# Unpadded queries in the attention scores, and moved waits at the stage seams, in an eight-core transformer block kernel

## What was changed

Queries are stored without padding: one GpSimd product instead of two, a transpose of 512 columns instead of 1024, and score matmuls over the 64 rows of a head, which start at row 0 or 64. Unused tiles (QZGAP, QBGAP) keep the addresses of the others. In the front part tile 11 gets a buffer of its own (HT), and the loads of tables and of the first two transposed inputs of attention 0 are issued two tiles later. In the first feed-forward block of each layer, three of the four ZN tiles are made by ScalarE and one by VectorE instead of GpSimd, with statistics taken up to a head later or a head earlier, and the first turning of ZN one head later. The second half of tile 2's rotation comes after the first head's copy. The transposed input of tile 2 of layer 1 is loaded before the last store of layer 0 instead of after it, and YL two loads one tile earlier.

```diff
--- before.py
+++ after.py
@@ -279,7 +279,8 @@
                 self.WOF = asb("WOF", [128, 4, D], BF16)
                 self.KR = asb("KR", [128, 4, RING, 128], BF16)
                 self.VR = asb("VR", [128, RING, HEADS, DH + 1], BF16)
-                self.QZ = asb("QZ", [128, 3, HEADS, 128], BF16)
+                self.QZ = asb("QZ", [128, 3, HEADS // 2, 128], BF16)
+                asb("QZGAP", [128, 3, HEADS // 2, 128], BF16)
                 self.PRB = asb("PRB", [128, 3, 640], BF16)
                 self.PTB = asb("PTB", [128, 3, 640], BF16)
                 self.OF = asb("OF", [128, 2, 4, 128], BF16)
@@ -293,7 +294,8 @@
                 self.QC = asb("QC", [128, 2, 1024], F32)
                 self.SQ = asb("SQ", [128, 1024], F32)
                 self.SX = asb("SX", [128, 2, 16, 2], F32)
-                self.QB = asb("QB", [128, 2, 1024], BF16)
+                self.QB = asb("QB", [128, 2, 512], BF16)
+                asb("QBGAP", [128, 2, 512], BF16)
                 self.KB = asb("KB", [128, 2, 512], BF16)
                 asb("HQGAP", [128, 4 * D - 128], BF16)
                 self.HQ = asb("HQ", [128, 2, CH, 128], BF16)
@@ -388,6 +390,8 @@
             return PO[:, 0:1024]
 
         def zb(g):
+            if g == 11:
+                return HT[:].rearrange("p k d -> p (k d)").bitcast(F32)
             if g < 12:
                 return Z[:, g % 2, :]
             return WR[:, 2 * (g - 12):2 * (g - 12) + 2, :].rearrange(
@@ -587,14 +591,15 @@
             else:
                 pe.wait_ge(act_done.sem, act_done.at("qc", l, g, 1 - g))
             S = R.score(g)
+            hr = slice(64 * (h % 2), 64 * (h % 2) + 64)
             i0 = 0
             while i0 < len(ch):
                 i1 = i0 + 1
                 while i1 < len(ch) and ch[i1][0] == ch[i1 - 1][0] + 1 and i1 != 4:
                     i1 += 1
                 masked = [m for m in range(i0, i1) if ch[m][1]]
-                i = pe.matmul(S[:, 128 * i0:128 * i1], R.QZ[:, n % 3, h, :],
-                              R.KR[:, h // 2, ch[i0][0]:ch[i0][0] + i1 - i0, :],
+                i = pe.matmul(S[:, 128 * i0:128 * i1], R.QZ[hr, n % 3, h // 2, :],
+                              R.KR[hr, h // 2, ch[i0][0]:ch[i0][0] + i1 - i0, :],
                               start=True, stop=not masked)
                 for m in masked:
                     i = pe.matmul(S[:, 128 * m:128 * m + 128], cbf("ident"),
@@ -668,7 +673,7 @@
                 fill_pe(pe, l, g, 0)
                 if g + 2 < 8 * NT:
                     score_pe(pe, l, g + 2)
-                if g == 8 * NT - 7:
+                if g == 8 * NT - 6:
                     zt_pe(pe, l, 0, 0)
                 fill_pe(pe, l, g, 1)
                 if g % 8 == OTHEAD and g > 8:
@@ -686,6 +691,8 @@
 
         def zt_pe(pe, l, fb, p):
             R = F[l]
+            if fb == 0 and p:
+                taken_yl(pe, l, 0, 2)
             taken_yl(pe, l, fb, 2 * p + 1)
             for half in range(2):
                 if fb == 0 and p == 0:
@@ -799,6 +806,8 @@
                 v.wait_ge(act_done.sem, act_done.at("r2", g))
                 if g >= 12:
                     v.wait_ge(pe_done.sem, pe_done.at("r", NPS - 1, 1))
+                elif g == 11:
+                    v.wait_ge(pe_done.sem, pe_done.at("tr", NT - 1))
                 elif g >= 2:
                     v.wait_ge(act_done.sem, act_done.at("y0", g - 2))
                     y0_landed(v, g - 2)
@@ -1110,32 +1119,34 @@
                 rope_v(v, l, n, 0)
                 ss_v(v, l, n, 1)
                 sf_v(v, l, n)
-                rope_v(v, l, n, 1)
+                if n < 2:
+                    rope_v(v, l, n, 1)
             max_v(v, l, 0)
             max_v(v, l, 1)
             for g in range(8 * NT):
                 n, h = g // 8, g % 8
                 pt_v(v, l, g)
-                if h == 0 and n >= 2:
+                if g == 0:
+                    rope_v(v, l, 2, 1)
+                elif h == 0 and n >= 2:
                     ya_v(v, l, n - 2, 1)
                 elif h == 1 and n:
                     rc_v(v, l, n - 1)
-                elif h in (2, 3) and n >= NT - 2:
-                    zh_v(v, l, n + 2 - NT, 0, h - 2)
-                elif h in (4, 5) and n >= NT - 2:
-                    if h == 4:
-                        za_v(v, l, n + 2 - NT, 0)
-                    zh_v(v, l, n + 2 - NT, 1, h - 4)
-                elif h in (3, 5) and n + 3 < NT:
+                if n >= NT - 2 and 0 <= h - (n + 3 - NT) <= 4:
+                    q = h - (n + 3 - NT)
+                    if q in (2, 4):
+                        za_v(v, l, n + 2 - NT, q // 2 - 1)
+                    if q < 4:
+                        zh_v(v, l, n + 2 - NT, q // 2, q % 2)
+                if h in (3, 5) and n + 3 < NT:
                     ss_v(v, l, n + 3, h // 2 - 1)
                 elif h == 6 and n + 3 < NT:
                     sf_v(v, l, n + 3)
-                elif h == 6 and n >= NT - 2:
-                    za_v(v, l, n + 2 - NT, 1)
                 elif h == 7 and n:
                     ya_v(v, l, n - 1, 0)
                 if g + 2 < 8 * NT:
                     max_v(v, l, g + 2)
+            zn0_v(v, l)
             rc_v(v, l, NT - 1)
             ya_v(v, l, NT - 2, 1)
             hb_v(v, l)
@@ -1170,11 +1181,17 @@
                 v.wait_ge(yl_in[l][k], 32 * (2 * fb + p + 1))
                 lnstat_v(v, R, R.YL[:, k, :], k, "zv", l, fb, 2 * p + k)
 
+        def zn0_v(v, l):
+            R = F[l]
+            v.wait_ge(act_done.sem, act_done.at("zr", l, 0, 1))
+            v.tensor_scalar(R.ZN[:, 2, :], R.YL[:, 0, :], R.MV[:, 0, 0:1], R.MV[:, 0, 2:3],
+                            ALU.subtract, ALU.mult
+                            ).then_inc(dve_done.sem, dve_done.tick("zn", l, 0, 2))
+
         def zn_v(v, l, fb, p):
             R = F[l]
             v.wait_ge(act_done.sem, act_done.at("zr", l, fb, p))
-            if fb:
-                v.wait_ge(pe_done.sem, pe_done.at("zt", l, fb - 1, p, 1))
+            v.wait_ge(pe_done.sem, pe_done.at("zt", l, fb - 1, p, 1))
             for k in range(2):
                 v.wait_ge(dve_done.sem, dve_done.n)
                 v.tensor_scalar(R.ZN[:, 2 * p + k, :], R.YL[:, k, :],
@@ -1490,12 +1507,17 @@
                         vr_s2(s, l, n + 3)
                     elif h == 7:
                         rn_s(s, l, n + 3)
-                elif n >= NT - 2 and h == 7:
+                elif n >= NT - 2 and h == n + 8 - NT:
                     p = n + 2 - NT
                     rstd_s(s, F[l], 0, 2, dve_done.at("zv", l, 0, 2 * p + 1),
                            "zr", l, 0, p)
+                elif n == NT - 2 and h == 7:
+                    zn_s(s, l, 0, 0)
+                elif n == NT - 1 and h == 0:
+                    zn_s(s, l, 0, 1)
                 elif n == NT - 1 and h in (2, 3, 4, 6):
                     hb_s(s, l, 0, 0, (h // 4,), range(2) if h in (2, 4) else range(2, 4))
+            zn_s(s, l, 1, 1)
             oc_s(s, l, 8 * NT - 1)
             hb_s(s, l, 0, 1, (0,))
             of_s(s, l, NT - 1)
@@ -1508,6 +1530,13 @@
             s.wait_ge(act_done.sem, act_done.n)
             s.activation(R.MV[:, k:k + w, 2:3], R.MV[:, k:k + w, 2:3], AF.Exp,
                          scale=-0.5).then_inc(act_done.sem, act_done.tick(*name))
+
+        def zn_s(s, l, p, k):
+            R = F[l]
+            s.wait_ge(pool_done.sem, pool_done.at("nm", l, p, k))
+            s.activation(R.ZN[:, 2 * p + k, :], R.YL[:, k, :], AF.Identity,
+                         bias=R.MV[:, k, 3:4], scale=R.MV[:, k, 2:3]
+                         ).then_inc(act_done.sem, act_done.tick("zn", l, 0, 2 * p + k))
 
         def hb_s(s, l, fb, p, halves=(0, 1), ccs=range(4)):
             R = F[l]
@@ -1696,10 +1725,6 @@
                       else pool_done.at("ai", NPS - 1))
             g.memset(R.SX[:, :, :, 1:2], 1e-24
                      ).then_inc(pool_done.sem, pool_done.tick("sx", l))
-            for p in range(2):
-                g.memset(R.QB[:, p, :], 0.0
-                         ).then_inc(pool_done.sem, pool_done.tick("qz", l, p))
-                g.wait_ge(pool_done.sem, pool_done.at("qz", l, p))
 
         def v1_g(g, l):
             g.memset(A[l].VR[:, :, :, DH:DH + 1], 1.0
@@ -1762,13 +1787,10 @@
             turned_qk(g, l, n, 1)
             if n >= 2:
                 g.wait_ge(qk_in[l][p], 32 * (n // 2))
-            for e in range(2):
-                g.tensor_tensor(
-                    R.QB[:, p, :].rearrange("p (i e d) -> p i e d", i=4, e=4)[:, :, 3 * e, :],
-                    R.T1[:, p, 0:512].rearrange("p (i e d) -> p i e d", i=4, e=2)[:, :, e, :],
-                    R.RN[:, n % 4, 0:8].rearrange("p (i e) -> p i e", e=2)[:, :, e:e + 1]
-                    .to_broadcast([128, 4, 64]),
-                    ALU.mult).then_inc(pool_done.sem, pool_done.tick())
+            g.tensor_tensor(R.QB[:, p, :].rearrange("p (h d) -> p h d", h=8),
```

(31 more changed lines are left out.)

## What the kernel has to compute

```python
# per batch row: x [2048, 1024]
x = x + _layernorm(rwkv(_layernorm(x)))        # W_k, W_v, W_r, a scan over time, W_o
x = x + _layernorm(ffn_stack(_layernorm(x)))   # two layers, each:

def _layer(x, wqkv, qs, ksc, wo, lg, lb, w1, b1, w2, b2):
    h = shift_token(x)                         # half of the channels come from the token before
    q, k, v = split(h @ wqkv)                  # 8 heads of 64
    q = l2norm(q) * qs; k = l2norm(k) * ksc
    q, k = rotary_xpos(q, k)
    o = local_attention(q, k, v)               # window of 512 keys back, causal, softmax
    x = x + o @ wo
    h = layernorm(shift_token(x)) * lg + lb
    a, g = split(h @ w1 + b1)                  # 1024 -> 2 x 2730
    return x + (a * gelu(g)) @ w2 + b2
```

## Baseline

| what | value |
|---|---|
| time, median of 3 | 1921.88 us (1921.29 to 1924.37) |
| the profiled execution | 1923.82 us, span of its slowest core 1921.9 us |
| spans of the cores | 1904.5 to 1921.9 us |
| TensorE busy | 1682.4 us (88%) |
| VectorE, ScalarE, GpSimd busy | 1046.0, 879.2, 583.7 us |
| chain that ended last | TensorE 68%, ScalarE 9%, issue 9%, VectorE 8%, GpSimd 3%, DMA 3% |
| 560 to 670 us (attention 0, full windows) | TensorE busy 103.28 of 110 us, granted clock 1.00, DMA share 0.92 |
| 670 to 721 us (end of attention 0) | TensorE busy 29.38 of 51 us, granted clock 0.83 |

### Its profile

The page is one execution under the profiler, slowest core; times in us unless marked ns, Lnnn a source line. Parts: engine busy times, 40 slices in busy tenths (PEclk is TensorE's granted clock), DMA queues, the critical chain, the costliest instruction groups (busy, mean ns, idle before and its releaser), DMA issues.

```text
span 1921.9 us, 32187 instructions; the slowest of 8 cores (1904.5 to 1921.9 us)
## 1 busy us (share of the span) xinstructions
PE 1682.4 (88%) x9904; PEld 822.7 (43%) x9904; DVE 1046.0 (54%) x1656; ACT 879.2 (46%) x1615; POOL 583.7 (30%) x650
## 2 busy tenths in 40 slices
PE   2848686777999959999999998899978999999997
PEld 1323232323566534444444443455643444444443
DVE  6979787856788852323323223688872342424323
ACT  5787878745677642222222111677752222222210
POOL 2212111124878541010201002887724030110302
PEclk9878677867899989999999999999988999999999
DMA  9501221296799839430503146499868631220301
GB/s 193 107 22 44 70 84 61 80 216 166 126 153 177 162 104 197 104 92 1 154 1 102 42 86 133 114 164 178 154 156 158 116 111 39 77 77 34 110 1 66
DMA packets 163259, 203.34 MB, mean 106 GB/s; under 512 B 91666, under 2 KB 104466, under 8 KB 163092
## 3 DMA queue, kind: packets, MB, share of 16 engines
q1 hardware_dynamic: 129556, 141.94, 27.5%
q0 software_dynamic: 33536, 59.35, 20.0%
HBM read 176.70 MB, written 54.54 MB: 120 GB/s over the span
## 4 chain that ended last, share of the span: by engine, by line
PE 68%; ACT 9%; issue 9%; DVE 8%; POOL 3%; DMA 3%; ACTq 0%; DVEq 0%; SPq 0%; POOLq 0%
PE bg_l L728 16%; PE by_l L757 16%; PE ba_l L728 15%; PE psa_l L569 6%; PE psa_l L596 3%; PE psa_l L609 2%; PE psa_l L641 2%; PE pr L456 2%; DVE MX_l L1076 2%; PE pk L456 1%; PE psa_l L618 1%; DMA y<-Z 1%; PE psa_l L600 1%; POOL ZN_l L1821 1%; ACT XR L1284 1%
## 5 line engine op out<-in xcount | busy, mean ns | idle before, releaser
L1212 DVE SCALAR_TENSOR_TENSOR HACT_l<-ba_l,SMW,GE_l 128x512 bf16<-128x512 f32 x168 | 126.1, 751 | 420.9 <-PE ba_l L728 401.1
L728 PE MATMUL bg_l<-HB_l,W1G_l 128*128 128x512 bf16 x1408 | 333.0, 379 | 0.0
L1540 ACT ACTIVATE GE_l<-bg_l,SMW 128x512 bf16<-128x512 f32 (+1 forms) x176 | 121.2, 689 | 448.9 <-PE bg_l L728 415.0
L728 PE MATMUL ba_l<-HB_l,W1G_l 128*128 128x512 bf16 x1344 | 317.5, 379 | 0.0
L757 PE MATMUL by_l<-W2P_l,HACT_l 128*128 128x512 bf16 x1408 | 307.3, 379 | 0.0
L1841 POOL TENSOR_TENSOR YS_l<-YS_l,B2B_l 128x1024 f32<-128x1024 f32 x32 | 75.0, 2344 | 612.4 <-DMA YS_l<-yb 374.2
L569 PE MATMUL psa_l<-WQKV_l,HQ_l 128*128 128x512 bf16 x768 | 234.5, 405 | 17.2 <-DMA HQ_l<-y 8.0
L1076 DVE TENSOR_REDUCE MX_l<-psa_l 128x1 f32<-128x640 f32 (+4 forms) x256 | 188.7, 738 | 46.9 <-PE psa_l L600 39.6
L1449 ACT ACTIVATE PRB_l<-psa_l,MX_l 128x640 bf16<-128x640 f32 (+4 forms) x256 | 187.4, 733 | 52.1 <-DVE MX_l L1076 41.7
L728 PEld LDWEIGHTS bg_l<-HB_l,W1G_l 128*128 128x128 bf16 x1408 | 137.9, 98 | 166.9 <-issue 2.1
L757 PEld LDWEIGHTS by_l<-W2P_l,HACT_l 128*128 128x128 bf16 x1408 | 137.2, 98 | 163.3
(11 more groups left out here) (163 smaller groups left out, 2456.2 us busy)
## 6 DMA issues: line engine op xcount, KB each, us to landing
W1G_l<-w1i POOLq DMA_DIRECT2D x10, 2048.0 KB, 21.6
YR_l<-ya SPq DMA_DIRECT2D x32, 512.0 KB, 5.1
yb<-YR_l SPq DMA_DIRECT2D x32, 512.0 KB, 5.7
YL_l<-yb SPq DMA_DIRECT2D x64, 256.0 KB, 4.4
YS_l<-yb SPq DMA_DIRECT2D x32, 512.0 KB, 3.4
W2P_l<-w2p POOLq DMA_DIRECT2D x10, 1024.0 KB, 48.0
ya<-YS_l SPq DMA_DIRECT2D x16, 512.0 KB, 2.7
out<-YS_l SPq DMA_DIRECT2D x16, 512.0 KB, 3.7
```

The lines of the kernel that those rows point to most:

```text
L728: i = pe.matmul(bank[:], R.W1G[j // 4][:, kc, s_ % 8 * 128: s_ % 8 * 128 + 128], R.HB[:, kc, :], start=(kc == 0), stop=(kc == CH - 1))
L1212: v.scalar_tensor_tensor(R.HACT[pr, j, :], (R.BG if last else R.BA)[jp][pr, :], smw(f"b1i{l}")[pr, 2 * j:2 * j + 1], R.GE[pr, jp, :], ALU. ...
L1540: s.activation(R.GE[po, jp, :], R.BG[jp][pi, :], AF.Gelu, bias=smw(f"b1i{l}")[pi, bc:bc + 1]).then_inc(act_done.sem, act_done.tick("gelu", ...
```

## Measured

Run time went up by 1.7%.

| kernel | median us | range of its runs | ratio to the kernel before, 95% interval |
|---|---|---|---|
| before | 1921.62 | 1921.29 to 1924.37 | |
| changed | 1958.78 | 1949.48 to 1959.25, and 2212.34 | 1.0174 [1.0137, 1.0211] |

The changed kernel is slower by 37 us, where 37 us less was forecast.

The account below looks back on a forecast made before the run. The prediction took TensorE to bound the attention stages in full windows, with time moving only at the seams: 10 + 22 + 5 = 37 us, from 1921.9 to 1885 us, range 1870 to 1904.

Parts of the forecast that it names:

- the unpadded queries give TensorE nothing, a score matmul streams the same columns over 64 rows as over 128: Attention stages in full windows: score matmuls stream the same columns over 64 rows, so their 116.6 us stay.
- The premise about columns: Score matmuls: one streams the same columns over 64 rows as over 128.
- The strongest case on the other side: Scores: each 128/64-row switch exposes a 98 ns weight load; 256 heads, two switches each, cost 50 us, 1935 us; slower 0.04.
- The step on the seams: Front part's end, attention ends and start of attention 1: the time moves there, 37 us gained in sum.
- End of the front part: VectorE's waits of 14.54 us before tile 11 and 2.39 us before tile 12 both go; counted as 10 us.
- The two attentions with their ends: End of each attention: ZN off GpSimd gains 5 us for the first pair, 6 for the last; 11 us a layer.
- Start of attention 1: Tile 2's transposed input, 11.33 us on the chain, loads sooner and hides; VectorE's rotations then bound, so 5 us.
- The step that GpSimd and the transposes are off the path: Attention stages in full windows: GpSimd and the transposes lie off the path that TensorE bounds; no gain counted.

## Review

### Why the prediction was wrong

**Main cause.** The changed kernel is 37 us slower because its score matmuls use 64 rows of TensorE's array and the matmuls around them 128, and each change between the two costs TensorE about 0.107 us. A mask step, a 128-row matmul of 128 columns, took 0.06 us between 128-row scores and 0.16 us between 64-row ones. In a head of the full windows the order is score, mask, score, mask: four changes. With 192 such heads and 64 heads of two changes there are 896 of them, 96 us of TensorE time. The changed kernel also moved waits at the stage seams, which gained 33 us, and so the net loss is 37 us. With everything else of the change kept and only the queries padded again, the kernel took 1888.75 us in place of 1958.78. With nothing changed but the row slice of the score operands, the kernel before went from 1922.72 to 1986.02 us. With the masks moved behind the scores, so that 384 changes fell away, the changed kernel took 1914.61 us, with the same matmuls.

**The step that failed: "the unpadded queries give TensorE nothing, a score matmul streams the same columns over 64 rows as over 128".** It held the score matmuls' busy time at 116.6 us; it became 142.5 us, and the masks were slowed with them. The premise about columns stands: two 64-row matmuls of 128 columns one behind the other took 0.21 us, which is one change and twice the 0.053 us of before. What was left out, and so put at nothing, is the passage from one form to the other. The timeline before could not show it, as it has no 64-row matmul. The Trainium skill, "TensorEngine Tiling (Array Packing)", section Key Properties, states it: changing the tiling mode, "not just tile", drains TensorE. The runs agree that a change costs time, 0.107 us; whether a drain is what takes it, they do not show.

**The strongest case on the other side was this very mechanism, with a chance of 0.04.** It was priced at two changes a head and the 98 ns of a weight load, 50 us. The price of one change was near. The number was not: the diff shows that masks, made by a 128-row identity, stand between the scores, so there are four changes in three heads of four. 896 x 0.107 us is 96 us, nearly twice that. Reading the order of matmuls in the function that issues the scores would have given it, and a mechanism that nothing in the profile spoke against deserved more than a chance of 0.04.

**Why 96 us of TensorE time cost only 60 to 70 us.** TensorE had idle time that absorbed some. Both attention stages together, from the turning of the first head's exponentials to the first feed-forward product, each column the median of the eight cores of one profile, in us:

| kernel | time | TensorE busy | TensorE idle |
|---|---|---|---|
| before | 502.9 | 431.7 | 68.5 |
| before, scores over 64 rows | 563.9 | 515.7 | 47.7 |
| changed, queries padded again | 475.5 | 427.8 | 49.6 |
| changed, masks behind the scores | 503.7 | 468.2 | 33.4 |
| changed | 544.8 | 515.0 | 31.1 |

Between the kernel with the queries padded again and the changed one TensorE's busy time grew by 87 us and its idle time shrank by 19. The first 512 changes (masks behind the scores) took 16 us out of the idle time and lengthened the stages by 28 us, 0.055 us each; the last 11 of the 55 us counted for them were not traced. The next 384 found only 2 us more to take and cost 41 us, 0.107 us each, the full price.

Part of the growth may be the clock. In attention 0 the mean granted clock was 0.98 with the queries padded again and 0.93 in the changed kernel, in attention 1 it was 0.96 and 0.95. That is some 37 us more at the lower of the two levels, an estimate of at most 18 us lost; why the clock was lower was not looked into. The loss does not hang on it. In the stretch from 560 to 660 us, at granted clock 1.00 in all three kernels, VectorE took the maximum of 54 heads in the kernel before, 47 in the changed one, and 55 with the queries padded again: 1.85, 2.13 and 1.82 us a head. That is 0.28 to 0.31 us more a head, and 54 to 60 us for 192 heads, by estimate.

**The step on the seams held in total, in part by luck: 37 us forecast, 33 measured with the seams alone,** that is, with the queries padded again. One term was far too large and the others somewhat too small. Here the profiled (slowest) core comes first and then the median of the eight cores, as a single core's landmarks are off by some us:

- End of the front part: 10 us were forecast. The first head came 465.46 - 461.38 = 4.1 us earlier, by the median 1.8 us. The old wait of 14.54 us of tile 11 for a store is gone. The wait of tile 12 for its input was to go too, but 3.71 us stand there in place of 2.39, and 5.55 us before tile 13. And the rotation tables, now loaded two tiles later, came onto the chain. These are the lines of the kernel with the seams alone, from its chain and from GpSimd's timeline:

```profile
408.76 20.03 DMA RT_l<-rot
...
429.00 2.33 POOL L1756 TENSOR_TENSOR RT_l<-RT_l,QKS_l 128x1024 f32<-128x1024 f32 x1 [14.12 <-DMA RT_l<-rot]
```

  GpSimd scales the tables in the middle of the last tiles' normalization and stood still until they had landed at 428.8 us. On the eight cores it stood 9.6 to 14.5 us; in the profile of the kernel before it did not wait for them. Most of the expected gain turned into this wait. That an earlier table load would give it back was not tried.
- The two attentions with their ends: 11 us each were forecast. They took 239.4 us in place of 255.3, and 242.5 in place of 251.5: 15.9 and 9.0 us. By the median they took 238.1 in place of 251.6 and 238.1 in place of 249.8: 13.5 and 11.7 us. In attention 1 of the slowest core a new wait of 4.91 us stands on the chain, for the YL load issued once ScalarE has made the second normalized tile. Three cores took 242.2 to 242.6 us there and the five others 236.7 to 238.7; whether this wait is what sets them apart was not tried. From the same chain:

```profile
1396.71 1.24 ACT ZN_l L1534
1398.02 0.32 SPq L2060
...
1398.39 4.91 DMA YL_l<-yb
```

- Start of attention 1: 5 us were forecast. From the last feed-forward product of layer 0 to the first head it is 25.4 us before and 19.8 with the seams alone: 5.6 us, and 6.0 us by the median.

**The step that GpSimd and the transposes are off the path held.** With the score matmuls over 64 rows in both, halving the product and the transposes took the kernel from 1986.02 to 1983.14 us, 3 us that lie within the spread of the runs. Over the whole kernel GpSimd was busy 548.1 us after in place of 583.7, and the hardware queue moved 137.75 MB in place of 141.94; the end of the kernel did not come earlier for it.

### What to carry to other kernels

- Before matmuls get a smaller contraction, write down the order in which the engine sees them and count the changes of row count. Here the zero padding that keeps all matmuls at 128 rows cost TensorE nothing against 64 rows, as 128 columns take 0.053 us either way; 64 rows mixed in cost 0.107 us at every passage. If 64 rows are wanted, group them: here moving the masks behind the scores took 44 us off.
- When a change bundles a few repairs of waits with a new data layout, price them apart: here -33 us and +70 us. When a load is moved out of the way of one wait, look for who needs it next.

### What the runs showed of the hardware

The cost of a change was the same at both levels of TensorE's clock. In a stretch of the changed kernel with granted clock 0.50, the lower of the two levels, 512 columns and three steps of 128 took

```profile
691.61 0.54 PE psa_l L601
692.14 0.22 PE psa_l L605
692.37 0.22 PE psa_l L601
692.58 0.22 PE psa_l L605
```

and the same four steps in the seams-alone kernel, 128 rows throughout, also at a granted clock of 0.50:

```profile
1388.36 0.43 PE psa_l L598
1388.78 0.11 PE psa_l L602
1388.89 0.11 PE psa_l L598
1389.00 0.12 PE psa_l L602
```

That is 0.10 to 0.11 us more a step, as at granted clock 1.00, where a mask step went from 0.06 to 0.16 us. At the lower level the columns take twice as long and the change does not, so it is no fixed number of columns. Whether it is a drain, a weight load that can't be brought forward, or both, the runs don't separate. In the timeline the weight load after a change begins together with its matmul, for the 64-row scores (both at 604.37 us) and for the 128-row mask behind them (604.63 and 604.64 us), where the load of before begins 0.2 us ahead of it (600.66 and 600.87 us).
